# Value products with the value columns stationary, and the result transposed back

**Profile.** One profiled execution on the slowest core, in us unless ns is written; L12 is line 12 of the kernel. 1 busy time (PEld: TensorE's weight loads), 2 busy tenths in 40 slices (PEclk: granted clock), 3 DMA queues, 4 the chain that ended last, 5 costly groups with the idle time before them and its releaser, 6 DMA issues.

```text
span 757.8 us, 11805 instructions
## 1 busy us (share of the span) xinstructions
PE 649.6 (86%) x4384; PEld 589.0 (78%) x4384; DVE 587.1 (77%) x1264; ACT 296.3 (39%) x619; POOL 390.8 (52%) x270
## 2 busy tenths in 40 slices
PE   0776988989979998999899999999999987964747
PEld 0675987878969997999799878998898976954626
DVE  4645966699658998897979887996898879965743
ACT  3402201732236434643274327532653254425311
POOL 0102111476445865585457644773567547855950
PEclk9955999897789999998999989996998899985858
DMA  8500000322004210421032103220222022203200
GB/s 318 176 0 1 1 1 1 93 76 56 2 3 127 70 42 8 135 70 43 1 114 80 61 1 114 70 70 1 86 70 64 21 68 91 81 2 125 89 23 15
DMA packets 26922, 46.82 MB, mean 62 GB/s; under 512 B 2800, under 2 KB 9456, under 8 KB 26736
## 3 DMA queue, kind: packets, MB, share of 16 engines
q1 hardware_dynamic: 26864, 46.05, 18.9%
HBM read 43.68 MB, written 2.36 MB: 61 GB/s over the span
## 4 chain that ended last, share of the span: by engine, by line
PE 59%; DVE 19%; issue 8%; POOL 6%; DMA 4%; ACT 4%; SPq 1%; POOLq 0%; DVEq 0%; ACTq 0%
PE bank L299 25%; PE bank L351 13%; PE bank L446 8%; DVE hbuf L939 5%; PE bank L509 4%; PE bank L418 4%; DVE n_stats L708 2%; POOL hbuf L986 2%; PE bank L317 2%; DVE gated L736 2%; DMA xr<-x_dram 2%; POOL hbuf L998 1%; POOL n_rstd L965 1%; ACT bank L640 1%; DMA raw_qkvg<-w_qkvg_dram 1%
## 5 line engine op out<-in xcount | busy, mean ns | idle before, releaser
L939 DVE TENSOR_TENSOR_SCAN hbuf<-bank,hstate,hbuf 128x256 f32<-128x256 f32 x256 | 177.5, 735 | 20.9 <-ACT bank L640 14.6
L986 POOL TENSOR_TENSOR hbuf<-du,b_rep 128x1024 f32<-128x1024 f32 x64 | 151.9, 2380 | 76.1 <-DVE du L928 46.6
L640 ACT ACTIVATE bank<-delta,a_neg 128x256 f32<-128x256 f32 x256 | 111.7, 469 | 134.8 <-DVE hbuf L939 132.0
L998 POOL TENSOR_TENSOR hbuf<-hbuf,c_rep 128x1024 f32<-128x1024 f32 x64 | 151.8, 2373 | 5.2
L299 PE MATMUL bank<-in_f_hi,gu_hi 128*128 128x256 f32 x384 | 118.6, 334 | 12.8 <-DVE hid L766 6.5
L351 PE MATMUL bank<-dn_int,hid 128*128 128x256 f32 x384 | 107.3, 422 | 1.4 <-DVE hid L766 1.3
L299 PE MATMUL bank<-in_f_lo,gu_hi 128*128 128x256 f32 x384 | 106.8, 303 | 0.0
L299 PEld LDWEIGHTS bank<-in_f_hi,gu_hi 128*128 128x128 f32 x384 | 81.8, 213 | 20.9 <-DVE hid L766 10.5
L567 ACT ACTIVATE hid<-bank,gate_half 128x256 f32<-128x256 f32 x96 | 44.9, 468 | 118.3 <-PE bank L299 118.3
L351 PEld LDWEIGHTS bank<-dn_int,hid 128*128 128x128 f32 x384 | 75.3, 209 | 12.8 <-DVE hid L766 2.0
L509 PE MATMUL bank<-cst,hbuf 128*128 128x128 f32 x512 | 75.1, 298 | 11.4 <-POOL hbuf L998 11.4
(11 more groups left out here) (155 smaller groups left out, 1313.4 us busy)
## 6 DMA issues: line engine op xcount, KB each, us to landing
b_rep<-bc_dram SPq DMA_DIRECT2D x64, 256.0 KB, 3.4
c_rep<-bc_dram SPq DMA_DIRECT2D x64, 256.0 KB, 3.4
xr<-x_dram SPq DMA_DIRECT2D x8, 256.0 KB, 5.9
out_dram<-xr SPq DMA_DIRECT2D x8, 256.0 KB, 2.1
raw_w<-w_dram SPq DMA_DIRECT2D x2, 768.0 KB, 11.3
raw_gu<-w_gu_dram SPq DMA_DIRECT2D x2, 768.0 KB, 12.6
raw_qkvg<-w_qkvg_dram SPq DMA_DIRECT2D x2, 512.0 KB, 7.1
cst<-consts_dram SPq DMA_DIRECT2D x1, 1024.0 KB, 9.5
```

What stands on the lines that cost most here:

```text
L640: nc.scalar.activation(banks[6][:, ft * T:(ft + 1) * T], delta[:, c % 2, ft, :], ACT.Exp, scale=a_neg[:, k:k + 1]).then_inc(decay_made, 1)
L939: nc.vector.tensor_tensor_scan(h, banks[6][:, ft * T:(ft + 1) * T], h, hstate[:, n, ft:ft + 1], ALU.mult, ALU.add).then_inc(scanned, 1)
L986: nc.gpsimd.tensor_tensor(hbuf[:, g % 3], du[:].unsqueeze(1).to_broadcast([P, 2, FT, T]), b_rep[:, g % RING].unsqueeze(2).to_broadcast([P, ...
L998: nc.gpsimd.tensor_tensor(h, h, c_rep[:, g % RING].unsqueeze(2).to_broadcast([P, 2, FT, T]), ALU.mult).then_inc(outs_made, 1)
```

**Starting point.**

| what | value |
|---|---|
| median of 3 runs | 754.52 us (754.48 to 763.75) |
| profiled execution | 759.6 us, span 757.8 us |
| TensorE matmul busy | 649.6 us (86%) |
| TensorE weight loads busy | 589.0 us (78%) |
| VectorE busy | 587.1 us (77%) |
| GpSimd, ScalarE busy | 390.8 us (52%), 296.3 us (39%) |
| chain that ended last | PE 59%, DVE 19%, issue 8%, POOL 6% |
| mean granted TensorE clock | 0.885 of full |

**Reference program.**

```python
q, k, v = split(h @ wq), split(h @ wk) * DH ** -0.5, split(h @ wv)   # 16 heads of 16
scores = einsum('bhsd,bhtd->bhst', q, k) * Dm[None]                  # Dm: causal decay mask
ret = einsum('bhst,bhtd->bhsd', scores, v)
ret = (ret - mean(ret)) * rsqrt(var(ret) + EPS)                      # per head
y = silu(h @ wg) * ret @ wo
x = x + y
```

**Patch.** The values of a pair of heads become the stationary operand, padded with zeros to 32 columns, and the probabilities are moved. Four head pairs write four blocks of 32 partitions. Bank 0 then holds features on partitions, so the state product is turned round too; ScalarE copies the bank out, TensorE transposes it back into bank 0, and the group norm goes on as before. Four waits per chunk on `probs_used` become two, `dr_hi` and `dr_lo` share memory with others, `squares` moves, and the lists of operations of all engines are put in another order, with the step's border moved: it lies ahead of the second half of the value products, and ScalarE and VectorE have one step more.

```diff
-        vtok = sb("vtok", [P, TT, D])
+        vpad = sb("vpad", [P, TT, HEADS // 2, 3 * DH])
+        vtok = vpad[:].rearrange("p t j (s e) -> p t j s e", s=3)[:, :, :, 0:3:2, :]
-        squares = probs[:, 0, :]
+        squares = probs[:, 1, :]
+        retT = probs[:, 0, :].rearrange("p (f t) -> p f t", f=FT)
...
-                    last = nc.tensor.matmul(banks[0][:, t * D + g * P:t * D + (g + 1) * P], qTd[:, g, tok],
-                                            retain[:, t, g, :], start=t == 0 and g == 0, stop=False,
+                    last = nc.tensor.matmul(banks[0][:, g * T + t * P:g * T + (t + 1) * P], retain[:, t, g, :],
+                                            qTd[:, g, tok], start=t == 0 and g == 0, stop=False,
...
-        def pe_values(pe, c, f, pair):
-            pe.wait_ge(probs_made, 8 * c + 4 * f + 2 * pair + 2)
-            for rg in (2 * pair, 2 * pair + 1):
-                for t in range(TT):
-                    for par in range(2):
-                        h = f * 8 + rg * 2 + par
-                        o = (t * 2 + par) * P
-                        last = nc.tensor.matmul(banks[0][:, t * D + h * DH:t * D + (h + 1) * DH],
-                                                probs[:, rg, o:o + P], vtok[:, t, h * DH:(h + 1) * DH],
-                                                start=False, stop=True, skip_group_check=True)
+        def pe_values(pe, c, f):
+            pe.wait_ge(probs_made, 8 * c + 4 * f + 4)
+            for t in range(TT):
+                for par in range(2):
+                    o = (t * 2 + par) * P
+                    for rg in range(4):
+                        last = nc.tensor.matmul(banks[0][32 * rg:32 * rg + 32, f * T + t * P:f * T + (t + 1) * P],
+                                                vpad[:, t, 4 * f + rg, DH * par:DH * par + 2 * DH],
+                                                probs[:, rg, o:o + P], start=False, stop=True, skip_group_check=True)
             last.then_inc(probs_used, 1)
...
+        def pe_values_turn(pe, c):
+            pe.wait_ge(ret_copied, c + 1)
+            for ft in range(FT):
+                for tt in range(TT):
+                    last = nc.tensor.transpose(banks[0][:, tt * D + ft * P:tt * D + (ft + 1) * P],
+                                               retT[:, ft, tt * P:(tt + 1) * P], ident)
+            last.then_inc(ret_turned, 1)
...
+        def act_values(act, c):
+            act.wait_ge(probs_used, 2 * (c + 1))
+            nc.scalar.activation(retT.rearrange("p f t -> p (f t)"), banks[0][:], ACT.Copy).then_inc(ret_copied, 1)
...
         def act_group_norm(act, c):
-            act.wait_ge(probs_used, 4 * (c + 1))
+            act.wait_ge(ret_turned, c + 1)
...
         def dve_clear(dve):
             nc.vector.memset(retain[:], 0.0)
+            nc.vector.memset(vpad[:], 0.0)
...
             if u >= 4:
-                dve.wait_ge(probs_used, 4 * c + (u - 4) // 2 + 1)
+                dve.wait_ge(probs_used, 2 * c + 1)
...
         def pe_step(pe, i, low):
+            pe_values(pe, i - 1, 1)
+            pe_gate_up(pe, i - 2, f2, 4, low)
+            pe_values_turn(pe, i - 1)
+            pe_down(pe, i - 2, f2, 0)
+            pe_down(pe, i - 2, f2, 1)
+            pe_gate_up(pe, i - 2, f2, 5, low)
+            pe_down(pe, i - 2, f2, 2)
+            pe_down(pe, i - 2, f2, 3)
+            pe_down(pe, i - 2, f2, 4)
+            pe_ret_turn(pe, i - 1)
...
```

More of the change, by code:

```diff
@@ L215, in program @@
         gated = sb("gated", [P, TT, D])
+        with ExitStack() as until_steps:
+            dr_hi, dr_lo = sb("dr_hi", [P, T], F32R, until_steps), sb("dr_lo", [P, T], F32R, until_steps)
         nrm_ffn, nrm_scan = sb("nrm_ffn", [P, TT, D]), sb("nrm_scan", [P, TT, D])
@@ L275, in program @@
         scores_made, probs_made, probs_used = sem("scores_made"), sem("probs_made"), sem("probs_used")
+        ret_copied, ret_turned = sem("ret_copied"), sem("ret_turned")
         ret_squared, ret_var, ret_root = sem("ret_squared"), sem("ret_var"), sem("ret_root")
@@ L401, in pe_outer @@
                     last = nc.tensor.matmul(banks[0][:, o:o + P], kdec[:, tt, f * P:(f + 1) * P],
-                                            vtok[:, tt, f * P:(f + 1) * P], start=True, stop=True)
+                                            vtok[:, tt, 4 * f:4 * f + 4], start=True, stop=True)
             last.then_inc(outer_made, 1)
@@ L438, in pe_values @@
         @per_chunk
-        def pe_values(pe, c, f, pair):
-            pe.wait_ge(probs_made, 8 * c + 4 * f + 2 * pair + 2)
-            for rg in (2 * pair, 2 * pair + 1):
-                for t in range(TT):
-                    for par in range(2):
-                        h = f * 8 + rg * 2 + par
-                        o = (t * 2 + par) * P
-                        last = nc.tensor.matmul(banks[0][:, t * D + h * DH:t * D + (h + 1) * DH],
-                                                probs[:, rg, o:o + P], vtok[:, t, h * DH:(h + 1) * DH],
-                                                start=False, stop=True, skip_group_check=True)
-            last.then_inc(probs_used, 1)
+        def pe_values(pe, c, f):
[7 more added lines that the diff above has]
+                                                probs[:, rg, o:o + P], start=False, stop=True, skip_group_check=True)
+            last.then_inc(probs_used, 1)
+        @per_chunk
+        def pe_values_turn(pe, c):
[5 more added lines that the diff above has]
+            last.then_inc(ret_turned, 1)
         @per_chunk
@@ L584, in act_keys_values @@
             act.wait_ge(kv_made, TT * c + tt + 1)
-            nc.scalar.activation(vtok[:, tt, :], banks[2 * tt][:, D:2 * D], ACT.Copy).then_inc(v_copied, 1)
+            if c == 0 and tt == 0:
+                act.wait_ge(cleared, 1)
+            nc.scalar.activation(vtok[:, tt], banks[2 * tt][:, D:2 * D].rearrange("p (j s e) -> p j s e", s=2, e=DH), ACT.Copy).then_inc(v_copied, 1)
         @per_chunk
@@ L1051, in pe_step @@
         def pe_step(pe, i, low):
+            pe_values(pe, i - 1, 1)
[8 more added lines that the diff above has]
+            pe_ret_turn(pe, i - 1)
+            pe_down(pe, i - 2, f2, 5)
+            pe_project(pe, i - 1)
+            pe_collect(pe, i - 3, 5)
+            pe_collect(pe, i - 3, 6)
+            pe_collect(pe, i - 3, 7)
+            pe_norm_turn(pe, i - 2, n4)
             pe_norm_turn(pe, i - 1, n2)
-            pe_collect(pe, i - 3, 7)
+            pe_state_inputs(pe, i - 2)
             pe_norm_turn(pe, i, n1)
-            pe_state_inputs(pe, i - 2)
             pe_gate_up(pe, i - 1, f1, 0, True)
@@ L1058, in pe_step @@
             pe_gate_up(pe, i - 1, f1, 1, True)
+            pe_queries(pe, i)
+            pe_gate_up(pe, i - 1, f1, 2, True)
             pe_norm_turn(pe, i - 3, n5)
-            pe_gate_up(pe, i - 1, f1, 2, True)
             pe_down(pe, i - 1, f1, 0)
             pe_gate_up(pe, i - 1, f1, 3, True)
-            pe_queries(pe, i)
+            pe_keys(pe, i)
             pe_down(pe, i - 1, f1, 1)
@@ L1067, in pe_step @@
             pe_gate_up(pe, i - 1, f1, 5, True)
+            pe_down(pe, i - 1, f1, 3)
+            pe_keys_values(pe, i, 0)
             pe_gate_up(pe, i - 3, f3, 0, low)
-            pe_keys(pe, i)
-            pe_down(pe, i - 1, f1, 3)
+            pe_down(pe, i - 1, f1, 4)
             pe_gate_up(pe, i - 3, f3, 1, low)
-            pe_down(pe, i - 1, f1, 4)
+            pe_down(pe, i - 1, f1, 5)
+            pe_gates(pe, i)
             pe_gate_up(pe, i - 3, f3, 2, low)
-            pe_down(pe, i - 1, f1, 5)
@@ L1075, in pe_step @@
-            pe_keys_values(pe, i, 0)
             pe_scan_skip(pe, i - 2)
+            pe_collect(pe, i - 2, 0)
             pe_keys_values(pe, i, 1)
+            pe_norm_turn(pe, i - 1, n3)
+            pe_collect(pe, i - 2, 1)
             pe_gate_up(pe, i - 3, f3, 3, low)
-            pe_gates(pe, i)
-            pe_collect(pe, i - 2, 0)
-            pe_norm_turn(pe, i - 1, n3)
+            pe_scores(pe, i, 0, 0)
+            pe_outer(pe, i)
+            pe_down(pe, i - 3, f3, 0)
             pe_gate_up(pe, i - 3, f3, 4, low)
-            pe_outer(pe, i)
@@ L1084, in pe_step @@
-            pe_collect(pe, i - 2, 1)
+            pe_scores(pe, i, 0, 1)
+            pe_collect(pe, i - 2, 2)
+            pe_down(pe, i - 3, f3, 1)
             pe_gate_up(pe, i - 3, f3, 5, low)
[L1086 to L1089, removed]
+            pe_gate_up(pe, i - 1, f2, 0, low)
             pe_down(pe, i - 3, f3, 2)
-            pe_gate_up(pe, i - 1, f2, 0, low)
+            pe_states(pe, i)
@@ L1092, in pe_step @@
+            pe_scores(pe, i, 1, 0)
+            pe_values(pe, i, 0)
+            pe_gate_up(pe, i - 1, f2, 1, low)
+            pe_collect(pe, i - 2, 3)
             pe_down(pe, i - 3, f3, 3)
[L1093 to L1096, removed]
             pe_gate_up(pe, i - 1, f2, 2, low)
+            pe_scores(pe, i, 1, 1)
             pe_down(pe, i - 3, f3, 4)
-            pe_scores(pe, i, 1, 0)
```

(269 more changed lines are left out.)

80 lines of the change are left out of this document (removed).

**Predicted.** TensorE, busy 70.29 of 73.00 us in the steady chunks, was taken to bound the kernel. Of 34 to 43 us leaving it, about two thirds, 26 us, would reach the end: 728 us, range 704 to 751.

**Outcome.** Run time went up by 1.1%.

The changed kernel takes 760.14 us (median of 20 runs, 756.37 to 765.45) against 754.50 us (20 runs, 745.66 to 763.75): a ratio of 1.0112, 95% interval 1.0089 to 1.0136. The ratio is that of the fast runs alone, which leaves out the seven runs of before from 756.99 us up; the two medians differ by 0.7%. It is 1.1% slower, where 3.5% faster was forecast.

The account below looks back on a forecast made before the run.

Parts of the forecast that it names:

- column blocks of the array overlap: Value products on TensorE: four column blocks run side by side, as score row blocks do, giving 2.6 to 3.8 us per chunk.
- the loading of 128 columns had set the pace of the value products: Old value products: a record moving 16 columns costs no less than a 128-column transpose (109 ns), so loading sets the pace.
- 40 to 60 ns per record: New value products in four column blocks: estimated cost of one record, 2.6 to 3.8 us per chunk.
- The 106 to 153 ns read off the old products: Old value products: cost of a record moving only 16 columns, as the prediction took it from the profile.
- 34 to 43 us leave TensorE: TensorE, whole kernel: net saving after four added transposes (0.44 us), 4.2 to 5.4 us per chunk.
- the copy and the turn lengthen the way to the group norm by 1.5 us: Between value products and group norm: copy and transpose back add an estimated 1.5 us, though FFN work lies beside it.
- about two thirds reach the end: Whole kernel: of the 34 to 43 us leaving TensorE, 26 us were taken to shorten the run.
- starts to wait less and to hold others more: VectorE, busy 62.33 of 73 us in the steady chunks: a reason why not all of TensorE's saving reaches the end.
- The rival that was named: Value products keep 7.0 us per chunk; copy, turn and new order cost the rest: about 752 us; within 2% had 0.21.

**Why the prediction was wrong.**

The main cause, shown: the change's new lists let the first carry of the retention state (two VectorE operations of 0.34 us that read two SBUF tiles) fall under two GpSimd products in a row. It then takes 4.0 us instead of 1.5 in five of the eight chunks. With only that carry and its mask moved ahead of the scan, the changed kernel took 737.2 us, 0.972 of the kernel before, where the changed kernel stood at 1.011. With the second carry and the group norm's root moved as well it took 727.6 us, 0.959. With the carries replaced by clears and nothing moved it took 737.8 us, 0.972.

- That column blocks of the array overlap: right. That the loading of 128 columns had set the pace of the value products fits, but no run varied it alone. The new products were estimated at 40 to 60 ns per record and measured at 32 to 47; they take 21.8 us in place of 69.9. The 106 to 153 ns read off the old products were 106 to 118 at the full clock; the 153 came from a piece with a granted clock of 0.68.
- That 34 to 43 us leave TensorE: right, at the upper end; 43.3 us of its busy time left.
- That the copy and the turn lengthen the way to the group norm by 1.5 us: about right. With the new products put into the lists of the kernel before, TensorE's idle time ahead of the later turn for `wo` grew from 5.7 to 15.6 us, 1.2 us per chunk; in the changed kernel's lists it is 12.2 us with the old products and 24.7 with the new, 1.6 us per chunk.
- That about two thirds reach the end: this step failed. It treated the rewritten lists of operations as free and VectorE's work as fixed, and took a third off for the copy, the turn and a VectorE that "starts to wait less and to hold others more". VectorE's busy time itself grew by 31 us: 19.1 in the carries, 9.2 in the root's first operation, some 9 in small operations of the norms, less a few elsewhere. In a stretch of about one chunk late in the kernel TensorE fell from 76.3 us in 79 to 69.6 in 81, and VectorE rose from 68.3 to 75.6: the limit moved from one engine to the other, and the chunk did not get shorter.
- The rival that was named (column blocks that do not overlap) was the wrong one: it doubted the new products, and the loss came from lines of the diff that seemed only to be reordered. It mentions the new order beside the copy and the turn, but without a price of its own.

The two parts of the change, apart: the new value products in the old lists gave 738.8 us, ratio 0.973; the new lists with the old products 814.9 us, ratio 1.074; both together 1.011. The products gain 2.7% in the old lists and 6.3 points in the new; the lists cost 7.4% with the old products and 3.9 points with the new. The forecast of 728 us is what the changed kernel reaches with its three waiting items moved, by luck of size: the mechanism that had to be removed for it was not foreseen.

By the Trainium skill, page "SBUF — State Buffer", section "Who interferes with whom", VectorE and GpSimd share a pair of SBUF ports, which is an exclusive lock, and a VectorE instruction with two SBUF inputs contends with a GpSimd instruction that reads SBUF. The trace agrees: the carry started at 414.53 us and ended 0.15 us after the second GpSimd product, while a clear of the same tile in the same place, which reads nothing, took 0.17 us per operation (0.30 us for two) under a running product. The same section says that `tensor_scalar` can contend with GpSimd too when it can run in a mode that uses both ports. The root's first operation, a `tensor_scalar` with one SBUF input, fits this: it took 1.88 us under a product, ending 0.04 us after it, and 0.18 us otherwise. No run here varied it alone.

It could have been read beforehand. In the trace of before the carry's operation had a median of 347 ns and a maximum of 2,478, which no change of shape explains: in one chunk the carry took 4.48 us under two products. The diff shows the carry moving behind a scan and GpSimd's collect moving up behind the same scan. Such a reading is not safe: made for the kernel before with its carry put behind the scan, it forecast about 4 us, and the carry took 0.59.

The first carry's move is worth 23 us by the medians and 3.9 points, about 29 us, by the ratios; the carries' own time fell by 20.4. The carry's wait was handed on: VectorE masks the scores behind it, and TensorE's idle time ahead of the scores fell from 17.3 to 5.2 us with the carry moved, and to 5.1 with the carries left out and nothing moved. So the earlier place by itself added little: the two runs differ by 0.6 us, though leaving the carries out also saves an estimated 5 us of work (0.3 us for each of 16).

What stays open: how the few us beyond the carries' own time come about. TensorE's busy time fell by 12.5 us with the carry moved, at a mean granted clock of 0.902 in place of 0.893, and what that is worth was not separated. Even with all three items moved TensorE idles 21.7 us ahead of the turn for `wo`, where it was 5.7 before the change. The first chunk starts 4.4 us later, which the moves did not mend; why stays open too.

**What to carry to other kernels.**

A diff that reorders the lists of engines is a change of its own: forecast it apart from the operation it comes with, and look for VectorE operations of one shape whose maximum is several times their median; those found here were waiting inside their busy time. Put VectorE operations that read two SBUF tiles where GpSimd is waiting for VectorE; the lists of both engines together decide where that is. For products with few moved columns, making the narrow operand stationary in column blocks cut their TensorE time to a third here; the way back through copy and transpose cost about 1.2 to 1.6 us per chunk.

**What the runs showed of the hardware that was not expected.**

- Four blocks of 32 columns overlap well: at a granted clock of 1.00 a record of 128 moved columns took 32 ns, against 106 to 118 ns for a record of 16 moved columns with 128 columns loaded. The Trainium skill, "TensorEngine Tiling (Array Packing)", section "Theoretical Speedup", gives up to 4x for a small dimension of 32. The trace neither confirms nor contradicts it: the busy time fell by 3.2, from 69.9 to 21.8 us, but the operands were swapped as well, and no run has the swapped products without the blocks.
- A pair of VectorE operations of 0.61 us can be held for 4.0 us by GpSimd: its first half (414.53 to 416.18 us) waited out one product, and its second half (416.10 to 418.56) the next, which started as soon as the first ended.
